# A three-stage decoder block on one core: the end of the first stage reordered, and attention probabilities transposed one unit later

**Profile.** How to read it: one execution, slowest core, us unless ns; L and a number is a source line. 1 busy time by engine, 2 the same in 40 slices (tenths; PEclk the granted TensorE clock), 3 DMA queues, 4 the chain that set the end, 5 groups by cost and what they waited for, 6 DMA issues and landing times.

```text
span 863.1 us, 19140 instructions
## 1 busy us (share of the span) xinstructions
PE 730.5 (85%) x6974; PEld 487.7 (57%) x6974; DVE 658.9 (76%) x1263; ACT 508.9 (59%) x1521; POOL 379.3 (44%) x427
## 2 busy tenths in 40 slices
PE   3698789788696995587889998999999769999996
PEld 1255455456473764244656565656566547777775
DVE  5979799678889847779998988898888993543443
ACT  4499675545368464477677777686866632432221
POOL 1944363344445355566654556545655561000000
PEclk9899999988797768798999999999999889999999
DMA  6021111510483500214300000000003000000000
GB/s 206 13 63 19 34 19 35 71 23 11 97 278 74 148 1 1 98 51 164 137 1 2 2 0 0 0 1 0 1 1 105 2 0 2 7 14 7 6 7 13
DMA packets 59271, 36.98 MB, mean 43 GB/s; under 512 B 41184, under 2 KB 50240, under 8 KB 59200
## 3 DMA queue, kind: packets, MB, share of 16 engines
q1 hardware_dynamic: 59200, 36.03, 15.1%
HBM read 30.99 MB, written 5.03 MB: 42 GB/s over the span
## 4 chain that ended last, share of the span: by engine, by line
PE 29%; DVE 12%; ACT 6%; POOL 6%; issue 5%; DVEq 0%; POOLq 0%; ACTq 0%
POOL rq L2241 4%; DVE qn L2328 3%; PE ptb L1954 3%; PE ptb L2041 3%; PE scb L2041 2%; ACT sq L2099 2%; PE scb L1924 2%; PE pjC L1913 2%; PE pjA L2016 2%; PE pjC L2016 2%; PE pjB L1899 2%; PE vb L2016 2%; PE pjB L2016 2%; PE pjA L1899 2%; PE pjC L1899 1%
## 5 line engine op out<-in xcount | busy, mean ns | idle before, releaser
L2241 POOL TENSOR_TENSOR rq<-rq,mhalf 128x4 f32<-128x4 f32 x96 | 102.6, 1069 | 7.5
L1210 POOL TENSOR_TENSOR acc<-acc,far 128x488 f32<-128x488 f32 x54 | 57.9, 1075 | 99.0 <-DVE acc L1361 99.0
L1361 DVE SCALAR_TENSOR_TENSOR acc<-ring,cw,acc 128x504 f32<-128x504 f32 x108 | 79.1, 734 | 19.2 <-ACT far L999 17.7
L719 PE MATMUL ring<-region 128*128 128x512 f16 (+1 forms) x156 | 52.8, 354 | 23.4 <-DVE acc L1361 11.2
L2240 POOL TENSOR_TENSOR rq<-ms,epsw 128x4 f32<-128x4 f32 x96 | 28.7, 299 | 98.7 <-ACT sq L2099 98.2
L998 ACT ACTIVATE acc<-ring,cw 128x512 f32<-128x512 f32 x54 | 36.9, 683 | 54.2 <-PE ring L721 53.4
L2289 POOL TENSOR_TENSOR gs_xq<-gs_xq,spare 128x1 f32<-128x1 f32 x8 | 1.5, 190 | 125.4 <-DVE gs_xq L2492 125.4
L720 PE MATMUL ring<-region 128*128 128x512 f16 (+1 forms) x156 | 53.1, 354 | 0.0
L721 PE MATMUL ring<-region 128*128 128x512 f16 (+1 forms) x156 | 52.9, 353 | 0.0
L2113 ACT ACTIVATE qT<-pjA,prm 128x512 f32<-128x512 f32 x32 | 24.9, 777 | 42.5 <-PE pjA L1913 42.2
L2473 DVE SCALAR_TENSOR_TENSOR region<-pjC,gs_xq 128x176 f32<-128x176 f32 (+1 forms) x40 | 16.0, 433 | 39.6 <-ACT gs_xq L2196 38.9
(11 more groups left out here) (345 smaller groups left out, 2268.9 us busy)
## 6 DMA issues: line engine op xcount, KB each, us to landing
region<-in_w SPq DMA_DIRECT2D x8, 512.0 KB, 4.5
region<-in_wproj SPq DMA_DIRECT2D x8, 512.0 KB, 5.8
region<-in_wu SPq DMA_DIRECT2D x4, 704.0 KB, 6.4
gs_xq<-in_w SPq DMA_DIRECT2D x4, 640.0 KB, 5.1
kq<-in_w SPq DMA_DIRECT2D x4, 512.0 KB, 7.6
region<-in_wd SPq DMA_DIRECT2D x4, 512.0 KB, 5.6
ud_dram<-region SPq DMA_DIRECT2D x48, 32.0 KB, 1.7
Ue<-ud_dram SPq DMA_DIRECT2D x3, 512.0 KB, 3.3
```

The costliest lines, as they stand in the source:

```text
L719: pe.matmul(out, stat_h, mov_h, start=start, stop=False)
L1210: pool.tensor_tensor(a[:, :, 3:], a[:, :, 3:], f[:, :, 0:T - 3], ALU.add).then_inc(summed, 1)
L1361: i = v.scalar_tensor_tensor(dst, src, cw[:, c, 3 - tap:4 - tap], dst, ALU.mult, ALU.add)
L2241: pool.tensor_tensor(rq[:, c], rq[:, c], mhalf[:], ALU.pow).then_inc(rq_done.sem, 1)
```

**Timings so far.**

| item | value |
|---|---|
| time, median of 3 runs (range) | 866.04 us (865.28 to 869.26) |
| the profiled execution's own time | 864.85 us |
| its span | 863.1 us |
| TensorE busy (PE) | 730.5 us, 85% |
| VectorE busy (DVE) | 658.9 us, 76% |
| ScalarE busy (ACT) | 508.9 us, 59% |
| GpSimd busy (POOL) | 379.3 us, 44% |
| mean granted clock of TensorE | 0.933 |
| third group's solve and read-out (283 to 313 us): PE busy, clock | 29.00 of 30 us, 0.62 |
| end of stage 1 (331 to 351.4 us): PE, DVE, ACT, POOL busy | 5.13, 15.49, 7.68, 10.46 of 20.4 us |
| attention loop (440 to 600 us): PE, DVE, ACT, POOL busy; clock | 149.24, 139.52, 117.81, 84.03 of 160 us; 1.00 |

**Task.**

```python
x = _layernorm(x + _L0_attn_ref(x, ...), axis=-1)             # stage 1
x = _layernorm(x + _L0_xattn_ref(x, ctx_2048, ...), axis=-1)  # stage 2
x = _layernorm(x + _L0_ffn_ref(x, ...), axis=-1)              # stage 3
# stage 1, per head:
    S = S * jnp.exp(gt)
    delta = (vt - kt @ S) * bt
    S = S + kt[:, None] * delta[None, :]
    return (S, qt @ S)
o_n = o * jax.lax.rsqrt(jnp.mean(o * o, axis=-1, keepdims=True) + NORM_EPS) * norm_w
o_n = o_n * jax.nn.silu(gg)
return o_n.reshape(B, T, -1) @ Wo
# stage 2, self- and cross-attention, 16 heads in 8 groups:
q = _ln(_fp8_linear_pertensor(ln_out, wq, ...)); k = _ln(...); v = ...
scores = jnp.einsum('bsghd,btgd->bghst', q, k) * scale
p = jax.nn.softmax(scores, axis=-1)
return jnp.einsum('bghst,btgd->bsghd', p, v)
catq = _div_clamp_fp8(cat, proj_smooth)
return jnp.einsum('bsi,oi->bso', catq, wproj) * (proj_in_scale * proj_w_scale)
```

**Modification.** At the end of stage 1, ScalarE makes both copies of the third group's first solution (VectorE made one of the two). The output products of groups 0 and 1 are placed between the third group's solve and read-out, partly instead of filler matmuls (`keep_running`), and only group 2's product stays behind. Three PSUM banks of their own serve the last turns and the last output. The final normalisation into X moves from VectorE to ScalarE, the deviation is taken for two tiles at a time, and the preparation of the weight chunks is reordered, with chunk 13 last. In stage 2, the transpose of the probabilities (`turn_p`) and its copy (`copy_p`) move from the end of unit n to the next unit, behind that unit's scores; `values` comes before `project`; VectorE takes the third `scale` ahead of the sum of the softmax, and the tile's sums behind the quantisation of the values, which waits for the first quarter of the projection only (`cat_used`).

Context lines are left out, and so are the new semaphores and the helpers' small edits.

```diff
@@ -40,7 +40,7 @@
-HIGHS = (0, 1, 2, 3, 4, 5, 6, 7, 9, 8, 10, 13, 11, 12, 14, 15)
+HIGHS = (0, 1, 2, 3, 4, 5, 6, 7, 8, 9, 10, 11, 12, 14, 15, 13)
...
@@ -563,16 +564,19 @@
-order += [("n2", 2)] + [("on", i) for i in range(6)] + \
-         [("out", i) for i in range(4)]
+order += [("n2", 2)] + [("on", i) for i in range(4)] + [("out", i) for i in range(3)]
...
+apart = {("on", 4): gram[1], ("on", 5): sol[1], ("out", 3): small}
...
-    return ring[place[kind, k] % 3]
+    return apart[kind, k] if (kind, k) in apart else ring[place[kind, k] % 3]
...
+    if (kind, k) in apart:
+        return apart[kind, k]
...
@@ -817,11 +821,7 @@
-if g < 2:
-    pe.wait_ge(w1_done, 2 * i)
-else:
-    pe.wait_ge(w1_done, 8 + j + 1)
-    pe.wait_ge(w1b_done, j + 1)
+pe.wait_ge(w1_done, 2 * i)
...
@@ -863,21 +863,26 @@
-def output(i):
-    pe.wait_ge(onl_done, 5 + i // 2)
-    pe.wait_ge(s_wol, 1)
-    out = claim(pe, "out", i)
-    for tt in range(2):
-        tok = slice((2 * i + tt) * P, (2 * i + tt + 1) * P)
-        for g in range(NG):
-            mm = split_mm(out[:, tt * D:(tt + 1) * D], onTh[:, g, tok], onTl[:, g, tok], woh[:, g, :],
-                          wol[:, g, :], g == 0, g == NG - 1)
-    mm.then_inc(out_ready, 1)
-def keep_running(n):
+def output(i, tt, groups):
+    if tt == 0 and 0 in groups:
+        pe.wait_ge(onl_done, 3 + i // 2)
+        pe.wait_ge(s_wol, 1)
+        claim(pe, "out", i)
+    if 2 in groups:
+        pe.wait_ge(onl_done, 5 + i // 2)
+    out = bank("out", i)
+    tok = slice((2 * i + tt) * P, (2 * i + tt + 1) * P)
+    for g in groups:
+        mm = split_mm(out[:, tt * D:(tt + 1) * D], onTh[:, g, tok], onTl[:, g, tok], woh[:, g, :],
+                      wol[:, g, :], tt == 0 and g == 0, tt == 1 and g == NG - 1)
+    if tt == 1 and 2 in groups:
+        mm.then_inc(out_ready, 1)
+def keep_running(n, spare=small):
...
-        pe.matmul(small[:], woh[:, 0, 0:P], woh[:, 0:2, :].rearrange("p g n -> p (g n)"), start=True, stop=True)
+        pe.matmul(spare[:], woh[:, 0, 0:P], woh[:, 0:2, :].rearrange("p g n -> p (g n)"), start=True, stop=True)
...
@@ -937,21 +941,34 @@
 keep_running(20)
-for k in range(3):
-    for j in range(2):
-        solve(2, k, j)
-        keep_running(2)
+solve(2, 0, 0)
+keep_running(4)
+solve(2, 0, 1)
+keep_running(4)
+solve(2, 1, 0)
+output(0, 0, (0, 1))
+keep_running(2)
+solve(2, 1, 1)
+output(0, 1, (0, 1))
+solve(2, 2, 0)
+output(1, 0, (0, 1))
+output(1, 1, (0, 1))
+solve(2, 2, 1)
+output(2, 0, (0, 1))
+output(2, 1, (0, 1))
 read_out(2, 0)
-keep_running(2)
+output(3, 0, (0, 1))
 read_out(2, 1)
-keep_running(24)
+output(3, 1, (0, 1))
+keep_running(10, sol[1])
 on_turn(4)
-keep_running(6)
+for i in range(2):
+    for tt in range(2):
+        output(i, tt, (2,))
 on_turn(5)
-output(0)
-output(1)
-output(2)
-output(3)
+for i in range(2, 4):
+    for tt in range(2):
+        output(i, tt, (2,))
 for t in range(NT):
...
@@ -1051,7 +1068,7 @@
-for b in range(2 if g < 2 else 1):
+for b in range(2):
...
@@ -1164,28 +1181,34 @@
 cut_high(7)
+cut_high(8)
 cut_average(9)
...
 cut_high(9)
+cut_high(10)
 square_out(2, 0)
+cut_high(11)
 square_out(2, 1)
-cut_high(8)
-cut_high(10)
+cut_high(12)
+on_high(4)
+cut_high(14)
+on_high(5)
+cut_high(15)
+affine_x(0)
+affine_x(1)
+affine_x(2)
+affine_x(3)
 cut_average(13)
...
 cut_high(13)
-on_high(4)
-on_high(5)
-cut_high(11)
-cut_high(12)
-for t in range(4):
-    affine_x(t)
-cut_high(14)
 for t in range(4, NT):
     affine_x(t)
-cut_high(15)
+act.wait_ge(rs_done, 3)
+for t in range(NT):
+    act.activation(X[:, t], w12[:].rearrange("p a n -> p (a n)")[:, t * D:(t + 1) * D], ACT.Identity,
+                   bias=st[:, t, 0:1], scale=rs[:, t:t + 1])
...
@@ -1233,14 +1256,24 @@
+def twice_deviation(i):
+    pool.wait_ge(mv_done, i + 1)
+    c = slice(2 * i, 2 * i + 2)
+    ch(pool.tensor_scalar(rx[:, c], mv[:, c, 1], 1.0 + EPS, EPS * EPS, ALU.mult, ALU.add))
+    pool.tensor_tensor(rx[:, c], rx[:, c], mhalf[:, 0:2], ALU.pow).then_inc(rx_done, 1)
...
-    pool.wait_ge(mv_done, i + 1)
...
-    ch(pool.tensor_scalar(rx[:, c], mv[:, c, 1], 1.0 + EPS, EPS * EPS, ALU.mult, ALU.add))
-    pool.tensor_tensor(rx[:, c], rx[:, c], mhalf[:, 0:4], ALU.pow).then_inc(rs_done, 1)
...
+def shift():
+    pool.wait_ge(rs_done, 2)
+    ch(pool.tensor_tensor(st[:, :, 0], mv[:, :, 0], rs[:], ALU.mult))
+    pool.tensor_scalar(st[:, :, 0], st[:, :, 0], -1.0, None, ALU.mult).then_inc(rs_done, 1)
...
@@ -1277,20 +1310,25 @@
 cut.center(pool, 4)
-cut.low_step(pool, 2)
 cut.center(pool, 5)
 cut.center(pool, 6)
+cut.low_step(pool, 2)
 cut.center(pool, 8)
...
 cut.low_step(pool, 9)
+cut.center(pool, 12)
+cut.center(pool, 14)
 rms(2, 0)
 rms(2, 1)
-cut.center(pool, 12)
+twice_deviation(0)
+twice_deviation(1)
+by_input(0)
+twice_deviation(2)
+twice_deviation(3)
+deviation(0)
+deviation(1)
+shift()
 cut.low_step(pool, 13)
-deviation(0)
-cut.center(pool, 14)
-deviation(1)
-by_input(0)
...
@@ -1466,24 +1500,17 @@
-    n = v.bn_aggr(mv[:, 2 * i + 1], st[:, 2 * i + 1])
-    if i % 2:
-        n.then_inc(mv_done, 1)
+    v.bn_aggr(mv[:, 2 * i + 1], st[:, 2 * i + 1]).then_inc(mv_done, 1)
...
-    v.wait_ge(rs_done, 2 * i + 1)
-    for t in range(4 * i, 4 * i + 4):
+    v.wait_ge(rx_done, i + 1)
+    for t in range(2 * i, 2 * i + 2):
...
-def normalise(i):
-    v.wait_ge(rs_done, 2 * i + 2)
-    for t in range(4 * i, 4 * i + 4):
-        v.tensor_scalar(X[:, t], row(t), mv[:, t, 0:1], rs[:, t:t + 1], ALU.subtract, ALU.mult)
...
@@ -1550,36 +1577,34 @@
 cut.low_step(v, 4)
-first_low(2, 0)
+cut.mean(v, 8)
+second(2, 0)
 cut.low_step(v, 5)
-first_low(2, 1)
+second(2, 1)
 cut.low_step(v, 6)
-second(2, 0)
-second(2, 1)
+cut.mean(v, 10)
 cut.low_step(v, 7)
-cut.mean(v, 8)
-cut.mean(v, 10)
-mean_square(2, 0)
-mean_square(2, 1)
 cut.low_step(v, 8)
 cut.mean(v, 12)
+cut.low_step(v, 10)
+cut.mean(v, 14)
+mean_square(2, 0)
+cut.low_step(v, 11)
+mean_square(2, 1)
 gated(2, 0)
-cut.low_step(v, 10)
+cut.low_step(v, 12)
+on_low(4)
 gated(2, 1)
-on_low(4)
+residual(0)
 on_low(5)
-cut.mean(v, 14)
-residual(0)
+twice_normalised(0)
 residual(1)
-cut.low_step(v, 11)
-twice_normalised(0)
 residual(2)
+twice_normalised(1)
 residual(3)
-cut.low_step(v, 12)
-twice_normalised(1)
 quant_x(0)
-normalise(0)
-normalise(1)
+twice_normalised(2)
+twice_normalised(3)
 cut.low_step(v, 14)
...
@@ -1925,11 +1951,11 @@
-def turn_p(n, te):
+def turn_p(n):
...
-    if te is not None:
-        yt_done.wait(pe, te, 1)
+    if n.off % UN == 1:
+        yt_done.wait(pe, Tile(n.off // UN - 1, n.reg, 1), 1)
...
@@ -1952,6 +1978,8 @@
+if h == NH2 // UN - 1:
+    i.then_inc(cat_used.sem, 1)
...
@@ -1964,20 +1992,20 @@
     scores(n)
+if l is not None:
+    turn_p(l)
 if m is not None:
...
     chunk(m, 3)
+if l is not None:
+    values(l)
 if te is not None:
     project(te, l)
-if l is not None:
-    values(l)
 if m is not None:
...
     turn(m, 2)
-if n is not None:
-    turn_p(n, te)
 if m is not None and (m.reg is not None or m.off + 1 < UN * NT):
...
@@ -2128,6 +2157,9 @@
     mean_square(m, 0)
+if l is not None:
+    copy_p(l)
+if m is not None:
     mean_square(m, 1)
...
@@ -2139,8 +2171,6 @@
     copy_v(m)
-if n is not None:
-    copy_p(n)
...
@@ -2177,9 +2207,10 @@
-down_high(0)
...
+copy_p(LAST.before())
+down_high(0)
...
@@ -2354,7 +2385,7 @@
-wp_ready.wait(v, Tile(l.off // UN - 1, l.reg, 1), 1)
+cat_used.wait(v, Tile(l.off // UN - 1, l.reg, 1), 1)
...
@@ -2369,15 +2400,13 @@
     scale(m, 1)
+    scale(m, 2)
 if n is not None:
     inv_sum(n)
-if m is not None:
-    scale(m, 2)
-if te is not None:
-    tile_sums(te)
 if l is not None:
...
 if te is not None:
+    tile_sums(te)
     tile_out(te)
...
```

More of the change, by code:

```diff
@@ L547, in stage1 @@
         gate_ready, gs_done = sem("gate_ready"), sem("gs_done")
-        sol_ready, w1_done, w1b_done, w2_done, wz_done, qe_done = (sem("sol_ready"), sem("w1_done"), sem("w1b_done"), sem("w2_done"),
+        sol_ready, w1_done,  w2_done, wz_done, qe_done = (sem("sol_ready"), sem("w1_done"), sem("w2_done"),
                                                               sem("wz_done"), sem("qe_done"))
@@ L552, in stage1 @@
         out_ready, res_done, mv_done, rs_done = sem("wo_ready"), sem("res_done"), sem("mv_done"), sem("rs_done")
+        rx_done = sem("rx_done")
         GATE_AT = {s: (s - 25) // 2 for s in range(25, 37, 2)}
@@ L905, in turn_x @@
                         pe.wait_ge(cut.prm_loaded, 32)
-                        pe.wait_ge(on_done, 2 * NG)
                     if t >= 4:
@@ L1415, in eliminate @@
                         yield
-                def first_low(g, j):
-                    v.wait_ge(sol_ready, 8 * g + j + 1)
-                    v.tensor_copy(w1[T:, half(j)], pair(g, j)[1][T:, :]).then_inc(w1b_done, 1)
                 def second(g, j):
@@ L1747, in stage23 @@
         x_done = sem("x2_done")
+        cat_used = sig("cat_used", 1)
         wu = cut.region[:, 0:NC3 * ew.size].bitcast(F16).rearrange("p (c l k n) -> p c l k n", c=NC3, l=2, k=KT)
@@ L2047, in _ @@
```

(3 more changed lines are left out.)

**Estimate beforehand.** It took TensorE, then VectorE's last cuts, to bound stage 1's end, and a nearly full TensorE the attention units. Solve 6 plus tail 9 less 3 gave 12; with attention's 5, 17 us: 849 us, range 838 to 860.

**Effect.** The edit saved 1.1% of the run time.

The changed kernel takes 857.58 us (median of 4 runs, 855.0 to 858.94), beside 867.22 us for the kernel before in the same comparison: a ratio of 0.989, 95% interval 0.9863 to 0.9916. By that ratio it is about 1.1%, or 9.5 us, faster.

A forecast was written before the change was run, and what follows sets the result against it.

The forecast's parts named there:

- The clock in the third group: Third group's solve and read-out: the wait goes, the clock stays up, some 25 us instead of 31, 6 us saved.
- The tail behind the read-out: Stage 1 from read-out to barrier: another 9 us should go by relieving VectorE, with 3 us taken back.
- one power of 2.91 us: Behind the read-out: GpSimd's power (2.91 us) comes next, then gating, turn and output.
- the 3 us given back: End of stage 1: deducted for ScalarE's chunk 13 and X at the end, and the power maybe waiting for two centres.
- The attention units: Stage 2: moving the turn of the probabilities saves 0.85 us per tile, 5 to 7 us over six to eight; counted 5.
- 0.45 us less in each of three units: Attention units, third turn to next scores: the turn of the probabilities leaves that chain, 0.45 us less three times per tile.
- 0.5 more in the unit with the projection: Attention unit with the projection: the moved turn delays everything behind it, 0.5 us more per tile.
- The sum: Whole kernel: 12 us from stage 1 plus 5 from the attention units, 17 us faster, 849 us.

**Why the prediction was right in direction and too high in size.**

**Main cause.** The change is 9.5 us faster mainly because TensorE keeps its full clock through the third group's solve and read-out, which take 23.45 instead of 30.95 us. Before, it stood idle for 1.00 us at VectorE's late copy of the first solution; the step behind it took 2.20 us and each of the next five 3.63 instead of 2.06. The window of the kernel before from that wait to the end of the read-out (span, busy us of PE, PEld, DVE, ACT, POOL, granted clock, DMA):

```profile
288.30:313.20 24.90, 24.86 (x395) 20.32 (x396) 11.73 (x17) 10.65 (x31) 8.75 (x4) 0.54 0.29 87
```

That is a clock near the lower of its two levels, 1.2 GHz. In the changed kernel (same columns) it is the upper one throughout:

```profile
284.50:308.00 23.50, 23.50 (x566) 20.17 (x566) 20.32 (x24) 18.44 (x42) 9.73 (x6) 1.00 0.42 137
```

The first stage's edits alone took 858.31 us (ratio 0.9899), as much as the whole change. Two single edits of the kernel before show the cause: with both copies on ScalarE and nothing else it took 854.5 us (ratio 0.9876), and with eight more filler matmuls in the idle stretch and VectorE's copy left as it was, 855.28 us (ratio 0.9903). Each alone gives as much as the whole change (0.989), within the intervals.

**The clock in the third group: right, sized low.** The prediction held that the idle us had brought the clock down and that the eight steps would take 25 instead of 31 us. They took 23.45 instead of 30.95 us: 7.5 saved, not 6.

The Trainium skill (TensorE: Matmul & The Clock Gate, section "What's actually happening") says that the throttled clock is the default and that activity releases it; the trace agrees in that the changed kernel, with work on TensorE without a break, kept 1.00, and the kernel before lost it behind a break. It differs in that behind the break 22.60 us of unbroken work, from 290.40 to 313.00 us, ran at 0.50 all the same; here the measurement decides.

**The tail behind the read-out: the step that failed.** The prediction expected 9 us less there and gave 3 back for GpSimd's powers and ScalarE's late work, 6 in all. Measured: no gain. From the end of the read-out to the barrier it was 38.20 us before (313.18 to 351.38) and 38.37 us after (307.98 to 346.35). Two things cancel:

- From the read-out's end to the end of the second half's high part (324.42 us before, 324.33 after) it takes 16.35 instead of 11.24 us, 5.1 more. VectorE reached the mean square of the first half at 310.24 us, 3.5 us after ScalarE's square (306.14 + 0.60 us), as chunk 12's mean, chunk 10's low part and chunk 14's mean stood ahead of it, and GpSimd had two centres ahead of the powers. With the powers put ahead of those centres, and the mean squares and the gating ahead of most of those cuts, the same stretch took 11.90 us, the barrier came 4.6 us earlier counted from the first solve step, and the kernel took 849.27 us. The prediction named one power of 2.91 us; two stand behind the read-out in the changed kernel, from 312.41 to 319.23 us, where before one of the two had begun at 310.36 us, ahead of the read-out's end.
- From there to the barrier it takes 22.02 instead of 26.96 us, 4.9 less, not 9: ScalarE now ends last. From 331.83 to 346.10 us it has no gap above 0.12 us, 7.57 us of it for chunk 13 (average, centre and high part), 3.0 for the last four tiles' affine and 4.05 for X. How much chunk 13 elsewhere would give was not tried.

In the first of the two stretches the clock has a share as well, which no run isolates. With 10 fillers instead of 24 ahead of the first turn, TensorE stood idle for 7.03 us before it and had 0.50 from 317 to 322 us. The second turn, whose input was ready at 321.71 us, started at 322.98, behind the first half's products, most of them at 0.42 instead of 0.27 us each:

```profile
317.92 1.12 PE L863 MATMUL gram<-consts,on 128*128 128x128 f32 x4 [7.03 <-DVE on L1484]
...
322.77 0.42 PE L725 MATMUL ring<-woh,region 128*128 128x256 f16 x1
322.98 0.71 PE L863 MATMUL sol<-consts,on 128*128 128x128 f32 x4
```

So the 3 us given back stood for two costs that came to 5.1 us in front and some 4 us of missed gain behind. The earlier cuts of the weight chunks, meant as a relief of the tail, stood ahead of the powers instead.

**The attention units: right in form, too large.** The prediction counted 0.45 us less in each of three units and 0.5 more in the unit with the projection, 5 us in all. In the steady part a tile took 39.53 us before (units of 9.09, 12.09, 9.19 and 9.16) and 39.27 after (8.88, 12.52, 9.08 and 8.79): 0.26 us less, where 0.85 was counted. The unit with the projection grew as expected, 0.43 us; the others gave 0.11 to 0.37. The step that failed: 0.45 us was to go between the third turn and the next unit's scores in each of the three. In two of them that distance fell from 1.92 to 1.61 and from 1.89 to 1.53 us, somewhat less than counted, and in the second of these the third turn itself came 0.15 us later behind its scores (7.35 instead of 7.20 us), waiting 0.60 us for VectorE. In the unit that gave 0.11 the third turn started 7.28 us behind the scores before and 7.23 after, but the next scores followed 1.91 and 1.85 us behind it. Those scores also need kT, ScalarE's third affine. Before (timeline, ScalarE and TensorE):

```profile
521.88 0.78 ACT L2113 ACTIVATE kT<-pjC,prm 128x512 f32<-128x512 f32 x1
...
523.10 1.15 PE L1924 MATMUL scb<-kT,qT 128*64 128x64 f32 x32
```

After:

```profile
515.82 0.77 ACT L2142 ACTIVATE qT<-pjB,prm 128x512 f32<-128x512 f32 x1
516.48 0.78 ACT L2142 ACTIVATE kT<-pjC,prm 128x512 f32<-128x512 f32 x1
...
517.31 1.15 PE L1950 MATMUL scb<-kT,qT 128*64 128x64 f32 x32 [0.20 <-ACT kT L2142]
```

Before, kT was ready 0.44 us ahead of the scores, and TensorE set their start. After, ScalarE was still at the second affine when the third turn ended, and the scores start 0.05 us behind kT. The waits of the changed kernel from 435 to 675 us (us in total, times, longest) have at the top of those of the scores:

```profile
PEld scb L1950 <- ACT kT L2142: 14.4, 21, 1.4
PE scb L1950 <- ACT kT L2142: 4.3, 13, 1.2
```

Before, from 440 to 680 us, these two were 7.5 and 0.3 us. From the barrier to the last scores the change gives 1.1 us. In the last part, behind the last scores, the three kernels with the new attention order took 179.2 to 180.9 us and the four with the old one 181.2 to 183.1 us; no run isolates which edit does that. The attention edits alone took 863.05 us beside 865.96, ratio 0.9993 (0.996 to 1.0026), so by the ratio none of their gain is shown.

**The sum.** Predicted 12 + 5 = 17 us, 849 us; measured 857.58 us, within the range of 838 to 860 us but with little more than half of the gain. By parts of the two profiles it was 7.3 us up to the barrier, 1.1 in the units, 2.2 behind them. Of these 10.6 us the later first solve step in the changed kernel's profile takes back 2.3, which leaves the 8.3 us between the two spans.

**What to carry to other kernels.**

Before moving work to hide a half-clock stretch, look at the instruction in front of the first slow one: here one idle us at a copy set the pace of the next 25 us, and eight filler matmuls there gave what the whole reordering gave. Where fillers are taken out, look at the clock behind them too: with 10 instead of 24 ahead of the first turn behind the read-out, TensorE ran at 0.50 from 317 to 322 us. When weight preparation is moved out of a stage's tail, check what it now stands in front of on every in-order engine: small steps on the path (a mean square, a power) belong ahead of it. Taking an instruction off an engine's list shortens a loop only where nothing else needed by the next one ends at the same time; look first for what ends second-last there.

**What the runs showed of the hardware that was not expected.**

An idle stretch of 1.00 us, and of 1.39 us in the kernel with the attention edits alone, was followed by steps at 3.63 us up to the end of the read-out. In the first of the two the granted clock was 0.54 over 24.90 us, though TensorE was busy for 24.86 of them. The clock did not come back between the steps; it rose only during the 24 fillers behind the read-out (0.50 from 313.1 to 316 us, 1.00 from 318 us).

A VectorE addition of 128 x 16 elements took 1.39 us in the changed kernel, and 0.17 us in its other half: it started at 310.94 us and ended at 312.33 us, with GpSimd's centre of a chunk running from 310.40 to 312.30 us. The Trainium skill (SBUF — State Buffer, section "SBUF: two separate sides") says that the two engines share a pair of ports, which a GpSimd instruction or a VectorE one with two inputs from SBUF, whichever starts first, holds for its whole length while the other blocks. The trace agrees for the centre: the small addition ended 0.03 us behind it. It differs for a power: while GpSimd's second power ran from 316.33 to 319.23 us, VectorE's product of `on` and `gs_xq`, which started at 317.17 us, took 0.69 us, as it did at 321.02 us with GpSimd idle; here the measurement decides.
